# Two-layer graph convolution: the bias-adding transfers are issued after the last tile of h

### What is the reference?

```python
def adjacent_mat(adj):                       # second layer
    adj = adj + jnp.eye(adj.shape[0])
    deg = jnp.sum(adj, axis=1)
    dinv = jnp.where(deg > 0, deg ** (-0.5), 0.0)
    return dinv[:, None] * adj * dinv[None, :]

h = relu(layernorm(x))                     # eps 1e-5
x = x + (adj @ (h @ weight) + bias)
h = relu(layernorm(x))
x = x + (adj @ adjacent_mat((adj + adj.T) * 0.5)) @ h
```

### Which lines change?

All 16 bias transfers are issued together once `s_h` has reached 16, after GpSimd's memsets and selects and before its column sums. VectorE now waits for the first group of four before tile 0's sum, and for the others before later iterations. Nothing else differs.

```diff
-            for t in range(0, NT, 4):
-                pool.wait_ge(s_h, t + 4)
-                add_bias(t, 4)
-
             nc.gpsimd.memset(col_sum[:, :], 0.0).then_inc(s_cinit, 1)
             nc.gpsimd.memset(same_row[:, :, :], 0.0).then_inc(s_same, 1)
...
+            pool.wait_ge(s_h, NT)
+            for t in range(0, NT, 4):
+                add_bias(t, 4)
+
             pool.wait_ge(s_cinit, 1)
             with pool.Fori(0, NT // 2) as i:
...
             transpose_rows(2, 0, 1)
-            for j in range(4):
-                dve.wait_ge(s_xb[j], 16 * 4)
...
+            def biased(j):
+                dve.wait_ge(s_xb[j], 16 * 4)
+
+            biased(0)
             take_x1(0, 0, BASE1)
             split_tile(2, 0)
             transpose_rows(3, 1, 1)
             for i in range(1, NT // 2 - 1):
                 layer1(2 * i, 0, i, BASE1 + TILE * (2 * i - 1))
+                if i in (2, 4, 6):
+                    biased(i // 2)
                 layer1(2 * i + 1, 1, i, BASE1 + TILE * (2 * i))
```

### Where does the old version spend its time?

One profiled execution on the slowest core, in us unless ns is written; L12 is line 12 of the kernel. 1 busy time (PEld: TensorE's weight loads), 2 busy tenths in 40 slices (PEclk: granted clock), 3 DMA queues, 4 the chain that ended last, 5 costly groups with the idle time before them and its releaser, 6 DMA issues. The chain is left out here.

```text
span 576.2 us, 9553 instructions
## 1 busy us (share of the span) xinstructions
PE 568.8 (99%) x3092; PEld 494.7 (86%) x3092; DVE 390.1 (68%) x507; ACT 285.4 (50%) x861; POOL 53.9 (9%) x58
## 2 busy tenths in 40 slices
PE   8999999999999999999999999999999899999997
PEld 6887888888888888888888888888889899999997
DVE  6888647565565546975644435539599998779772
ACT  4577797677677673433232422135826333333330
POOL 0333411113113111000000000000000000000000
PEclk9999999999999999999999999999999999999999
DMA  7997989756757557799966766622225444442411
GB/s 231 243 204 150 245 248 292 201 163 217 198 164 219 145 180 185 191 231 242 221 200 175 208 188 196 192 73 73 74 91 165 125 150 130 147 146 79 144 38 36
DMA packets 79679, 97.94 MB, mean 170 GB/s; under 512 B 6176, under 2 KB 55328, under 8 KB 77344
## 3 DMA queue, kind: packets, MB, share of 16 engines
q1 hardware_dynamic: 77056, 92.95, 57.8%
q0 software_dynamic: 2304, 4.20, 4.3%
q10 hardware_dynamic: 288, 0.39, 0.2%
HBM read 76.55 MB, written 20.97 MB: 169 GB/s over the span
## 5 line engine op out<-in xcount | busy, mean ns | idle before, releaser
L407 PE MATMUL acc<-act_hi,blk_hi 128*128 128x512 f32 (+2 forms) x768 | 275.2, 358 | 0.5 <-DVE blk_lo L906 0.5
L409 PE MATMUL acc<-act_hi,blk_lo 128*128 128x512 f32 (+2 forms) x768 | 275.0, 358 | 0.0
L408 PE MATMUL acc<-act_lo,blk_hi 128*128 128x512 f32 (+2 forms) x768 | 275.0, 358 | 0.0
L906 DVE TENSOR_TENSOR blk_lo<-tr,blk_hi 128x1024 fp32r<-128x1024 f32 (+2 forms) x79 | 114.3, 1448 | 79.4 <-ACT blk_hi L726 60.3
L407 PEld LDWEIGHTS acc<-act_hi,blk_hi 128*128 128x128 f32 x768 | 145.1, 189 | 21.7 <-issue 0.7
L409 PEld LDWEIGHTS acc<-act_hi,blk_lo 128*128 128x128 f32 x768 | 145.1, 189 | 21.4
L408 PEld LDWEIGHTS acc<-act_lo,blk_hi 128*128 128x128 f32 x768 | 145.1, 189 | 21.2
L643 ACT ACTIVATE blk_hi<-tr 128x128 fp32r<-128x128 f32 x256 | 75.3, 296 | 39.2 <-issue 18.7
L726 ACT CAST blk_hi<-tr 128x1024 fp32r<-128x1024 f32 x32 | 33.7, 1052 | 111.6 <-PE acc L409 101.8
L817 ACT CAST blk_hi<-tr 128x1024 fp32r<-128x1024 f32 x29 | 30.3, 1051 | 46.3 <-PE acc L409 37.3
L643 ACT ACTIVATION_READ_ACCUMULATOR blk_hi<-tr 128x1 f32 x256 | 48.0, 187 | 0.0
(11 more groups left out here) (115 smaller groups left out, 584.1 us busy)
## 6 DMA issues: line engine op xcount, KB each, us to landing
tr<-adj_t_blocks SPq DMA_DIRECT2D x50, 512.0 KB, 4.5
nat<-in_adj_dram SPq DMA_DIRECT2D x64, 256.0 KB, 5.8
adj_t_blocks<-tr SPq DMA_DIRECT2D x16, 1024.0 KB, 3.9
nat<-in_adj_dram SPq DMA_DIRECT2D x128, 128.0 KB, 3.0
late<-adj_t_blocks SPq DMA_DIRECT2D x10, 512.0 KB, 5.1
res<-in_L_gnn_bias_dram POOLq DMA_DIRECT2D x16, 256.0 KB, 10.2
out_dram<-res SPq DMA_DIRECT2D x62, 64.0 KB, 3.0
res<-in_x_dram SPq DMA_DIRECT2D x8, 256.0 KB, 7.4
```

What stands on the lines that cost most here:

```text
L407: nc.tensor.matmul(dst, w[0], a[0], start=first, stop=False)
L408: nc.tensor.matmul(dst, w[0], a[1], start=False, stop=False)
L409: return nc.tensor.matmul(dst, w[1], a[0], start=False, stop=last)
L906: nc.vector.tensor_tensor(lo, raw, hi.bitcast(fp32), ALU.subtract).then_inc(s_blo, 1)
```

### How fast was the old version?

| what | value |
|---|---|
| time, median of 3 | 578.19 us (578.02 to 578.63) |
| the profiled execution: its time / its span | 578.03 us / 576.2 us |
| busy: PE, DVE, ACT, POOL | 568.8 (99%), 390.1 (68%), 285.4 (50%), 53.9 (9%) us |
| granted TensorE clock | 1.00 throughout |
| DMA share in windows of 5 us from 50 to 80 us | 0.55, 0.85, 1.10, 0.84, 1.05, 0.47 |
| take_x1 of tiles 0 and 1 begins | 70.16 and 80.94 us |
| ScalarE's split of tile 2 begins | 70.11 us |
| first wait of PE, for the identity that GpSimd makes | 1.9 us |
| longest `add_cols` from 58 to 108 us | 2.33 us |
| 16 bias transfers, issue to landing | median 10.2 us (4.2 to 15.1) |

### What did the forecast say?

TensorE was taken to bound the kernel, so only a new TensorE wait could move the end: 578.2 us plus 3.3 us of waiting for tile 3 gave 581.5 us, range 577.9 to 588.0 us.

### Did it help?

Run time went up by 1.9%.

The changed kernel took 589.53 us (median of 4, 588.98 to 590.52) against 578.41 us for the kernel before, measured beside it: 11.1 us more, ratio 1.0192 (95% interval 1.018 to 1.0204). The profiled execution is the longest of the four (590.52 us, span 588.7 us, against a span of 576.2 us before). TensorE was busy 572.4 us, 97% of the span.

A forecast was written before the change was run, and what follows sets the result against it.

The forecast's parts named there:

- What bounds the kernel: TensorE bounds it where the change acts: longest wait for another engine 0.6 us up to 250 us; only a new wait matters.
- GpSimd's issuing and the column sums: Sixteen issues take about 14.2 us, done by 66.5 us; column sum at 68.8 us, before ScalarE wants it at 70.1 us.
- The link through VectorE's order: Tile 3's subtraction stands behind the transpose awaiting tile 4's load: done at 90.37 us, TensorE continues at 91.8, slack 1.4 us.
- The slip of the load: Tile 4's 1 MB load shares with the backlog, lands 3 to 8 us later; TensorE waits 2 to 6 us, taken as 3.3.
- the backlog near 77.5 us: Bias transfers move 18.6 us of DMA work into a stretch with about 4 us free, leaving some 12 us.

### Why the prediction had the direction and the chain, and not the size

**The main cause.** The sixteen bias transfers, issued in one burst from 53 us on, were still on the DMA engines until about 98 us and shared them packet by packet with the loads and stores of adj. From 70 to 78 us the loads and stores moved 0.54 MB instead of 1.90 MB. The rows of tile 4, asked for at 78 us, reached VectorE at 96.8 us instead of 85.9 us, the subtraction of tile 3 stood behind them, and TensorE waited 9.0 us. After the wait TensorE ran at a granted clock of 0.50 for a while, which cost 2.9 us more. With only the burst undone the kernel took 578.5 us, the time before.

**What bounds the kernel: right.** The prediction said that TensorE's longest wait for another engine after its start was 0.6 us, so that only a new wait could move the end. The one new wait is 9.0 us, and the time rose by 11.1 us.

**GpSimd's issuing and the column sums: right.** The prediction worked out 14.2 us for sixteen issues and found that the column sums would just be in time. The issues took 14.41 us; the column sum that ScalarE's next split needed ended at 68.0 us, and that split, at 70.76 us, was released by TensorE, as the wait in front of it shows: `[2.89 <-PE acc L409]`.

**The link through VectorE's order: right.** The prediction named the 1.4 us of slack between the subtraction of tile 3, which stands behind the transpose of tile 4, and TensorE. With the two steps swapped and the burst kept, the kernel took 582.1 us, 7.4 us less; the same swap in the kernel before changed nothing (578.7 us).

**The slip of the load: wrong, and this is the step that failed.** The prediction priced the backlog near 77.5 us at 12 us of engine time, let the load of tile 4 share with it, and expected that load 3 to 8 us later. The backlog was about right: at 78 us, 1080 of its 2304 packets were still to come, 11.6 us at the prediction's price. But the slip was 10.9 us. The prediction counted one load of 1 MB against the backlog, and a store of 1 MB went in ahead of that load on the same queue. Before, this store was issued at 70.39 us, took 6.9 us and was over when the load for tile 4 went out; in the changed kernel it took 17.0 us, from 71.05 to 88.0 us. The first quarter of the load landed at 90.4 us, 2.3 us behind the store. With transfers of half the width, with only eight of them and with plain copies the first quarter landed within 0.3 us of the store. The load for tile 3, at 68.05 us, was late as well (transposed at 83.01 instead of 77.15 us). By these traces the queue that was held up passed the lateness of each transfer on to the next. No run took the store away.

Nor did the engines' busy time price the backlog. With every transfer at half width, 813 packets were left at 78 us, 5.6 us at their busy time; the slip was still 9.2 us, and the kernel took 588.0 us. With eight whole transfers, the same bytes, 7 packets were left and the time was 579.5 us. What does price it is open. Bytes do not: these two kernels have the same. Packets alone do not: sixteen plain copies, 1280 packets, took 591.8 us, eight accumulating transfers, 1152 packets, took 579.5 us. Nor does the moment when the backlog is through: about 92 us with half the width and with plain copies, about 98 us in the changed kernel, and the load of tile 4 took 17.0, 18.1 and 18.6 us from its issue to VectorE. The number of transfers fits all four bursts, but no run varied it by itself.

The Trainium skill, "DMA: Bandwidth & Descriptors", section "SWDGE vs HWDGE vs iDMA", says that the software queue and the hardware queue feed different queues inside each engine, which serves them in turn. This trace agrees: 438 packets of each passed from 78 to 86 us, though it was 462 to 292 from 70 to 78 us.

**The clock: missing.** The sum had no term for it. After 9.0 us without work, TensorE ran at a granted clock of 0.50, and tile 3's aggregation took 13.8 us instead of 10.9 us. That is 2.9 us that no queue explains. With the two steps of VectorE swapped, where the wait was 2.6 us, the clock stayed at 1.00. The Trainium skill, "TensorE: Matmul & The Clock Gate", section "What's actually happening", puts an idle TensorE at 1.2 GHz; the trace agrees, with 0.50.

**The sum as it should have been.** 9.0 us of wait and 2.9 us of slow clock are 11.9 us; the profiled execution's span grew by 12.5 us, and 0.6 us of that was already there at 70 us (VectorE's first sum began at 70.78 instead of 70.16 us). The median, 11.1 us, is smaller, since the profiled execution was the longest of its kernel. The prediction had 3.3 us, and its range ended at 588.0 us.

### What carries over to other kernels?

Transfers that nobody waits for soon are not free when they are put into one burst: look at what else the DMA engines owe in that stretch, counting everything on the delayed queue up to the load that matters, the stores ahead of it too. Do not price a backlog by its bytes or by the engines' busy time alone: half the bytes in as many transfers cost nearly as much here. And when the slip exceeds the slack, look at the order of the engine in between: here the subtraction for the tile that TensorE wanted next stood behind a transpose with a load to wait for. A long wait of TensorE can also have a tail at the lower clock: 2.9 us after a wait of 9.0 us here, none after 2.6 us.

### What did the runs show of the hardware that was not expected?

- Transfers of half the width were through only some 6 us sooner (about 92 instead of 98 us) and passed hardly faster beside the loads: 922 packets of all queues in 8 us against 877. VectorE got its tile at 95.06 instead of 96.77 us.
- Plain copies from the same queue held the loads up as much as the accumulating ones (tile 4 took 18.1 us from issue to VectorE, against 18.6 us); the page counts 1280 packets for them instead of 2304, for the same 4.20 MB.
- The late start of 0.6 us lay in the first microseconds of the profiled execution. The timeline of PE in the changed kernel:

```profile
5.93 1.49 PE L500 MATMUL acc<-spare 128*128 128x128 f32 x6
7.21 0.98 PE L416 MATMUL acc<-spare,nxt 128*128 128x128 f32 x4
```

  and in the kernel before:

```profile
5.89 0.83 PE L500 MATMUL acc<-spare 128*128 128x128 f32 x6
6.56 0.60 PE L416 MATMUL acc<-spare,nxt 128*128 128x128 f32 x4
```

  It does not belong to the change. The same burst with VectorE's two steps swapped, which is the same kernel up to there, took 0.83 us for those six, as did the kernel with the transfers spread again, while the kernel before with only the swap took 1.17 us. What it comes from was not tried.
